# Filling layer 2's first factor for chunks 1 and 2 by two Relus into PSUM, and issuing chunk 0's swap earlier

**Profile.** One profiled execution on the slowest core, in us unless ns is written; L12 is line 12 of the kernel. 1 busy time (PEld: TensorE's weight loads), 2 busy tenths in 40 slices (PEclk: granted clock), 3 DMA queues, 4 the chain that ended last, 5 costly groups with the idle time before them and its releaser, 6 DMA issues.

```text
span 256.9 us, 3450 instructions; the slowest of 8 cores (252.3 to 256.9 us)
## 1 busy us (share of the span) xinstructions
PE 247.8 (96%) x914; PEld 171.5 (67%) x914; DVE 232.5 (91%) x226; ACT 217.6 (85%) x479; POOL 227.0 (88%) x108
## 2 busy tenths in 40 slices
PE   8998999699999999999999999999999999999994
PEld 3434467377768777686768777787777777787662
DVE  3798798599999999999999999999999999996991
ACT  4477685889988999989997998989998997978872
POOL 0659799699969999999999999997899999998890
PEclk9999999999999999999999999999999999999999
DMA  6999578766659373585837684394937475602000
GB/s 143 267 263 274 146 183 267 201 245 164 275 96 366 77 280 137 142 328 98 362 84 238 212 253 170 73 375 95 362 90 294 143 205 213 212 28 64 5 0 10
DMA packets 18804, 47.78 MB, mean 186 GB/s; under 512 B 3232, under 2 KB 3360, under 8 KB 18784
## 3 DMA queue, kind: packets, MB, share of 16 engines
q1 hardware_dynamic: 18784, 47.56, 59.4%
HBM read 38.54 MB, written 0.10 MB: 150 GB/s over the span
## 4 chain that ended last, share of the span: by engine, by line
PE 85%; DMA 5%; POOL 3%; issue 3%; ACT 3%; SPq 0%; DVE 0%; ACTq 0%; POOLq 0%; DVEq 0%
PE y L459 40%; PE y L470 21%; PE y L449 19%; PE y L494 3%; DMA hidden<-hidden 3%; POOL zl L302 2%; DMA swapped<-hidden 2%; PE y L486 1%; ACT zh L519 1%; POOL w2l L679 1%; ACT hidden L541 1%; ACT hidden_ps L535 1%; ACT top L576 0%; POOL sq_low L671 0%; ACT top L584 0%
## 5 line engine op out<-in xcount | busy, mean ns | idle before, releaser
L302 POOL TENSOR_TENSOR zl<-z,zh 128x1024 fp32r<-128x1024 f32 x89 | 210.9, 2404 | 12.7 <-ACT zh L519 12.5
L519 ACT ACTIVATE zh<-z 128x1024 fp32r<-128x1024 f32 x89 | 94.0, 1069 | 8.8 <-DVE z L757 8.5
L459 PE MATMUL y<-zh,w2h 128*128 128x512 f32 x188 | 82.8, 440 | 3.4 <-ACT zh L519 3.4
L459 PE MATMUL y<-zh,w2l 128*128 128x512 f32 x188 | 73.8, 392 | 0.0
L757 DVE TENSOR_TENSOR z<-swapped_ps,x_rot 128x1024 f32<-128x1024 f32 x56 | 65.9, 1215 | 0.6 <-ACT swapped_ps L568 0.6
L757 DVE TENSOR_TENSOR z<-hidden_ps,x_rot 128x1024 f32<-128x1024 f32 x52 | 62.5, 1216 | 4.3 <-ACT hidden_ps L548 3.7
L449 PE MATMUL y<-z,raw_w 128*128 128x512 f32 x136 | 63.7, 592 | 0.0
L470 PE MATMUL y<-zl,w2h 128*128 128x512 f32 x188 | 56.0, 397 | 0.0
L459 PEld LDWEIGHTS y<-zh,w2h 128*128 128x128 f32 x188 | 35.3, 188 | 19.7 <-issue 8.8
L302 DVE TENSOR_TENSOR zl<-z_ps,zh 128x1024 fp32r<-128x1024 f32 x33 | 40.2, 1218 | 3.9 <-ACT zh L519 3.9
L459 PEld LDWEIGHTS y<-zh,w2l 128*128 128x128 f32 x188 | 35.4, 188 | 11.6 <-issue 5.0
(11 more groups left out here) (40 smaller groups left out, 172.3 us busy)
## 6 DMA issues: line engine op xcount, KB each, us to landing
x_rot<-x_rots SPq DMA_DIRECT2D x60, 512.0 KB, 6.2
x_row<-x_rows SPq DMA_DIRECT2D x15, 256.0 KB, 3.9
swapped<-hidden SPq DMA_DIRECT2D x32, 64.0 KB, 2.0
swapped<-hidden SPq DMA_DIRECT2D x16, 128.0 KB, 2.4
hidden<-hidden SPq DMA_DIRECT2D x15, 128.0 KB, 2.2
sq_parts<-sq_high SPq DMA_DIRECT2D x28, 64.0 KB, 2.0
raw_w<-w SPq DMA_DIRECT2D x4, 256.0 KB, 11.8
sq_parts<-sq_low SPq DMA_DIRECT2D x14, 64.0 KB, 1.9
```

The costliest lines, as they stand in the source:

```text
L302: eng.tensor_tensor(zl[:, slot(step), :], from_z, zh[:, slot(step), :].bitcast(F32), ALU.subtract).then_inc(s_low[step.kind], 1)
L459: mm = pe.matmul(y, w[:, step.k * PAIR + j, :], zh[:, slot(step), j * C:(j + 1) * C], start=step.first() and j == 0 and w is wh, stop=Fals ...
L519: act.activation(zh[:, slot(step), :], from_z, ACT.Copy).then_inc(s_high, 1)
```

**Starting point.**

| what | value |
|---|---|
| time, median of 3 runs | 259.18 us |
| the profiled execution: its own time, span of the slowest core (0) | 258.69 us, 256.9 us |
| spans of cores 0 to 7 | 256.9, 252.3, 254.9, 255.7, 256.6, 255.2, 255.2, 254.8 us |
| wait of TensorE for ScalarE's zh, cores 0 to 7 | 3.9, 0.7, 1.9, 4.8, 2.9, 1.9, 1.5, 1.8 us |
| busy, core 0 | TensorE 247.8, VectorE 232.5, ScalarE 217.6, GpSimd 227.0 us |
| core 0, 16 to 58 us (three stretches of 14 us) | TensorE busy 13.01, 13.23, 11.61; VectorE 11.94, 13.78, 10.42 us |
| core 0, 58 to 72 us, then six stretches of 28 us to 240 us | TensorE busy 14.00, then 28.00 in each |
| granted clock of TensorE | 1.0 on six cores, 0.991 and 0.992 on cores 2 and 4 |
| hidden<-hidden, 128 KB, x15 | median 2.2 us from issue to landing |
| raw_w<-w (w2), 256 KB, x4 | median 11.7 us from issue to landing |
| one zl<-z,zh on GpSimd | 2.4 us, up to six in a round |

**Reference program.**

```python
def _cin(x, weights, biases):          # x: (1024, 32, 64)
    hidden, finals = x, []
    for i, (w, b) in enumerate(zip(weights, biases)):       # two layers of size 128
        z = jnp.einsum('bhd,bfd->bhfd', hidden, x).reshape(B, hidden.shape[1] * F, D)
        y = jax.nn.relu(jnp.einsum('bcd,oc->bod', z, w) + b[None, :, None])
        if i != n_layers - 1:
            hidden, direct = (y[:, :size // 2, :], y[:, size // 2:, :])
        else:
            direct = y
        finals.append(direct)
    return jnp.concatenate(finals, axis=1).sum(-1)
```

**Change tried.** For chunks 1 and 2, as for chunk 0, ScalarE writes `hidden_ps` by two half Relus from the layer-1 sums at step 5 of the round, once VectorE has made the last product of the previous chunk that reads it. Their doubling DMA and their copy at step 8 go away; both stay for chunks 3 to 15. `hiddens(chunk)` counts the writes of `hidden_ps` anew, and TensorE waits for the Relus before it overwrites the sums. In SyncE's program chunk 0's swap, which waits for chunk 0's hidden rows, now stands ahead of the load of w2's last quarter; the loads of `x_sq` and of chunk 2's first rotations are in another order behind it.

```diff
+HALVED = 3
         def hiddens(chunk):
-            return chunk + 2
+            return 2 * min(chunk + 1, HALVED) + max(chunk + 1 - HALVED, 0)
# swap(chunk), SyncE
-                if chunk:
-                    wait(sp, s_hidden_ps, hiddens(chunk - 1))
+                if chunk >= HALVED:
+                    sp.wait_ge(s_hidden_ps, hiddens(chunk - 1))
                     sp.dma_start(hidden[HID:P, :], hidden[0:HID, :]).then_inc(s_doubled, 16)
# SyncE's first loads
             load_row(2)
+            swap(0)
             load_w2(3)
+            load_rot(2, 0)
             load_x_sq(0)
-            swap(0)
-            for g in range(2):
-                load_rot(2, g)
+            load_rot(2, 1)
# TensorE, ahead of layer 2 of chunk 1
+                    pe.wait_ge(s_hidden_ps, hiddens(1))
                     pe.wait_ge(s_hidden, 2)
# TensorE, ahead of layer 1 of each chunk from 2 on
-                    pe.wait_ge(s_hidden_ps, hiddens(0))
+                    pe.wait_ge(s_hidden_ps, hiddens(min(step.chunk, HALVED) - 1))
# relu_hidden(chunk), ScalarE
                 if not chunk:
                     act.wait_ge(s_w1[1], 16)
+                elif chunk < HALVED:
+                    act.wait_ge(s_prod, hidden_half_done(chunk - 1))
+                if chunk < HALVED:
                     for half in range(2):
                         act.activation(hidden_ps[half * HID:(half + 1) * HID, :], y[0:HID, :],
                                        ACT.Relu, bias=bias_of(1, slice(0, HID))).then_inc(s_hidden_ps, 1)
                 wait(act, s_swapped, 48 * chunk)
-                wait(act, s_doubled, 16 * (chunk - 1))
-                wait(act, s_hidden_ps, hiddens(chunk - 1) if chunk else 0)
+                if chunk > HALVED:
+                    act.wait_ge(s_doubled, 16 * (chunk - HALVED))
+                    act.wait_ge(s_hidden_ps, hiddens(chunk - 1))
# copy_hidden(chunk), ScalarE
-                act.wait_ge(s_doubled, 16 * chunk)
+                act.wait_ge(s_doubled, 16 * (chunk - HALVED + 1))
# ScalarE's program
-                if step.at == COPY_HIDDEN_AT and step.round < NCHUNK - 1:
+                if step.at == COPY_HIDDEN_AT and HALVED <= step.round + 1 < NCHUNK:
                     copy_hidden(step.round + 1)
```

**Estimate beforehand.** After the start TensorE sets the end. Taking its zh waits off each span moves the slowest core from 256.9 to about 253.7 us, 3.2 us; less 0.2, 259.2 - 3.0 = 256.2 us, between 254.3 and 258.4.

**Outcome.** Run time went down by 1.0%.

The kernel after takes 256.44 us (median of 4 runs, 255.77 to 256.90) against 259.18 us, a ratio of 0.9895 with a 95% interval of 0.9851 to 0.9939: 2.7 us, about 1%, faster.

A forecast was written before the change was run, and what follows sets the result against it.

The forecast's parts named there:

- the likeliest of the three: Chances given for the whole kernel: faster by over 1% 0.58, within 1% 0.35, slower by over 1% 0.07.
- This step of the prediction: ScalarE, chunks 1 and 2: removing two doubling waits and two copies, adding four half Relus, nets 1.4 us.
- TensorE keeps what it wins early: TensorE, busy in every stretch from 58 to 240 us, never gives back early losses; 3.9 us on core 0.
- GpSimd's small slack: GpSimd, up to six 2.4 us subtractions per 14.1 us round: 0.2 us taken off for a smaller wait coming back.
- The step that failed: ScalarE at chunk 0's swap: issued earlier, without 0.5 MB of loads ahead, it should win most of 1.26 us.
- The sum: Spans less TensorE's waits for zh, 250.9 to 253.7 us: slowest core from 256.9 to about 253.7, gain 3.2 us.
- The way to the other side: w2's last quarter, issued later, lands at 28.8 us, rounding 4.7 us late, about 261 us; held unlikely, no separate chance.
- the queue of the first loads: w2's loads: their median 11.7 us was mostly this queue, nearly drained by 17 us.
- the waits of 2.29 and 3.34 us of one core: ScalarE on core 0, waiting for the doubling of chunks 1 and 2; the change removes both.

The follow-up runs named there:

- the order alone: Kernel before with only SyncE's first loads in the order of after, chunk 0's swap ahead of w2's last quarter; ratio 1.0079, median 260.9 us.

**Why the prediction was right, and where it was not.**

The prediction was 256.2 us, between 254.3 and 258.4, and faster by over 1% as the likeliest of the three. Measured were 256.44 us and a ratio of 0.9895 (0.9851 to 0.9939), so a gain of 1.05% whose interval reaches to both sides of 1%: whether it is over 1% stays open.

**The main cause: ScalarE no longer stands behind the doubling transfers of chunks 1 and 2.** It works in order; ahead of each copy into `hidden_ps` it waited for a 128 KB transfer, and the rounding that TensorE needs stood behind that copy. Here zh is ScalarE's rounded copy of a product z, and `hidden_ps` the bank that holds the first factor of layer 2's products. In the mean of the eight cores the waits were 2.8 us for chunk 1 and 1.3 us for chunk 2, and TensorE stood idle for zh 2.4 us; after, 0.35 us. With the Relus alone and the loads in the old order the ratio was 0.9886 (0.9767 to 1.0004, from two runs), and a core's span less the start of its first Relu 239.0 us, as in the full change (239.0) and 2.8 us below before (241.8). With the two transfers issued as before but not waited for, it was 238.7 us, so it was the wait and not the traffic. This step of the prediction held.

**TensorE keeps what it wins early; this held too.** The prediction argued that, busy in every stretch from 58 to 240 us, it gives nothing back. Its waits for zh fell by 2.1 us in the mean of the cores and the spans by 2.8 us, from 255.2 to 252.4: nothing was given back. The prediction took 0.2 us off for GpSimd's small slack; one wait for zl, 0.5 us on the slowest core, is what came of it.

**The step that failed: the earlier issue of chunk 0's swap should win most of the 1.26 us that ScalarE waited for it.** It won nothing in time. Put ahead of w2's last quarter in the old kernel, it made it slower (ratio 1.0079, 1.0031 to 1.0126): the wait for the swap went, but chunk 1's doubling landed 7.5 instead of 4.9 us after its issue, and ScalarE waited 4.4 to 5.2 us there. The loads held back behind the swap are the likely reason, as they are now issued between it and that doubling. With the Relus in place nobody waits for chunk 1's doubling and the order is neutral: ScalarE's wait for chunk 0's swap falls from 0.9 to 0.06 us in the mean, but one for chunk 1's swap comes in, 0.5 us in the mean and up to 1.5, where with the old order there was none; TensorE's wait for zh falls only from 0.5 to 0.35 us, and the span less first Relu stays at 239.0. The prediction took a wait of ScalarE for a gain and did not ask what the delayed loads would meet next. The Trainium skill, "DMA: Bandwidth & Descriptors", section "Two DMAs through the same engine are not ordered", says that within one queue of one DMA engine descriptors start in order but are pipelined. The 7.5 us of a 128 KB transfer issued behind loads, against 2.2 us in the median of the whole span before, agrees with the start in order.

**The sum left terms out, and that it came within 0.2 us is partly luck.** It took TensorE's waits for zh off each core's span, kept the largest remainder, 253.7 us, and took 0.2 us off for leftovers: 3.0 us of gain, so a slowest core of 253.9 us. In the profile it spanned 254.8 us: core 2 kept 1.4 us of waits for zh, with waits of ScalarE for late loads of `x_sq` (1.22 us) and `x_row` (1.05 us) ahead of them, and the sum had no such term. Against that, the gain was taken off the median of 259.18 us, while the 256.9 us belong to an execution of 258.69 us; these 0.5 us made the forecast of the time look nearer than that of the span.

The other term is the clock. A wait of TensorE was worth more than its length where the clock fell behind it. Core 4 before, TensorE's wait and two stretches of 4 us, with the granted clock third from the right:

```profile
32.63 0.47 PE L459 MATMUL y<-zh,w2h 128*128 128x512 f32 x1 [2.92 <-ACT zh L519]
...
32.00:36.00 4.00, 3.37 (x11) 2.59 (x12) 3.78 (x5) 3.90 (x5) 3.44 (x2) 0.75 1.08 200
36.00:40.00 4.00, 4.00 (x15) 3.09 (x14) 4.00 (x4) 2.49 (x3) 4.00 (x3) 0.82 0.80 287
```

From 34.19 to 37.17 us its matmuls started 0.43 instead of 0.23 us apart. Core 2 shows the same behind its wait of 1.95 us (0.98 and 0.59 in the two stretches from 28 us). The shortfalls are 0.43 of 4 us, 1.7 us, on each of the two, and up to 240 us there are none on the other six: 0.4 us in the mean of the eight, somewhat over half of the difference between the 2.8 us won and the 2.1 us of waits for zh. The rest of the difference was not traced. After, no stretch of 4 us of any core from 16 to 240 us is below full. For the time, which the slowest core sets, the clock weighs more. In the 29 further runs of the kernel before, 41 of 232 cores had a mean granted clock of 0.993 or less; they spanned 256.6 us in the mean and the others 254.7, and the slowest core was one of them in 18 runs. In the runs with the Relus for both chunks (the full change, the Relus alone, and the transfers issued but not waited for) none of 72 was. With TensorE's wait in the kernel with the loads reordered alone filled by three matmuls on zeros, the clock stayed full on the cores where at most 1.4 us of idle time were left, and the ratio went from 1.0079 to 1.0026.

**The way to the other side did not come.** Had w2's last quarter taken 11.7 us again from its later issue, about 261 us were forecast. It was issued at 17.75 us on core 0, landed 5.8 us later, and was there without a wait at 24.60 us. The argument that the 11.7 us were mostly the queue of the first loads fits this.

**Chunk 1's Relus alone won nothing,** which the prediction, naming the waits of 2.29 and 3.34 us of one core side by side, did not see. With the Relus for chunk 1 alone the ratio was 1.0013 (0.9966 to 1.0059) with the new order of loads and 1.0070 (1.0034 to 1.0106) with the old: ScalarE arrived earlier and waited 3.2 us in the mean for chunk 2's doubling instead of 1.3, and chunk 2's copy began 30.7 and 30.1 us after the first Relu, against 30.4 before. With the old order the slowest core had a mean granted clock of 0.993 or less in all ten runs. Chunk 2's Relus alone were not tried, so it is open whether they would win anything without chunk 1's.

**What to carry to other kernels.**

When an in-order engine waits for several small on-chip transfers behind bulk loads, removing the first wait lets it arrive sooner at the next: look at when the next transfer lands, not at how long the wait before it is, and remove them up to the first that lands in time. Moving one transfer forward in a shared queue moves others back; name which wait they will end. Price an idle time of the matmul engine with the matmuls behind it, too, by their distance in the trace. And where the slowest of several cores sets the time, count over many runs how often a core is hit, not only how hard.

**What the runs showed of the hardware that was not expected.**

- The granted clock fell after waits of TensorE of 1.8 to 3.7 us, but not after all of them. It fell behind 1.81 us on core 7 of the kernel with chunk 1's Relus and the old order (0.80 and 0.77 in the stretches from 44 to 52 us), and not behind 2.58 us on core 0 of the same run, nor behind 1.85 us on core 0 before. In the kernel with the order alone, the mean of 32 to 36 us was 0.57 to 0.81 on cores 0 to 5, and on core 0 the 512-column matmuls from 32.47 to 35.03 us started 0.43 us apart, and from 35.34 us on 0.23 to 0.24 us. With three matmuls on zeros in the wait, the stretches from 28 to 40 us were at 1.00 on seven of the eight cores. These are its two levels, 1.2 and 2.4 GHz, and a figure between is a mean of both. The Trainium skill, "TensorE: Matmul & The Clock Gate", section "Wait — 56ns, not 53.3ns?", has 426.7 and 215.7 ns from start to start for 512 columns at these levels; the trace's 0.43 us agrees, and its 0.23 us is a little more.
- A transfer of 128 KB within SBUF took 2.2 us to land in the median of all chunks before. In rounds where four loads of 512 KB had been issued ahead of it, it took 7.5 us (the loads reordered alone), 8.6 us (chunk 1's Relus alone) and 7.2 us in the median of two (the transfers issued but not waited for).
